# Three small VectorE operations of the norm groups are issued one iteration later, and GpSimd's Newton steps with them

### What is the reference?

```python
def _layernorm(x, axis=-1, eps=1e-05):
    m = jnp.mean(x, axis=axis, keepdims=True)
    v = jnp.var(x, axis=axis, keepdims=True)
    return (x - m) / jnp.sqrt(v + eps)

xn = _layernorm(x)                      # x: 8 x 1024 x 256
def step(W, inp):                       # the memory, a scan over 1024 steps
    xt, vt = inp                        # vt = xn @ Wkv[256:].T + bkv[256:]
    y = xt @ W.T
    gW = scale * ((y - vt).T @ xt)
    return W - eta * gW, y
s = scan(step, W0, xn)
g = silu(experts(xn))                   # softmax router, top 6 of 16, 256 x 256 each
out = x + s * g
```

### What does the change do?

`guesses` of the groups from 4 on leave the end of VectorE's iteration, where they stood behind `weights_total`, and go into the next iteration, behind the residual and `mark` and ahead of `choose` and `silu`. The three Newton steps of these groups move one iteration on as well. No operation is added or dropped.

```diff
 EARLY_NORMS = 3
+
+LATE_NORMS = EARLY_NORMS + 1
@@ gpsimd
-                for n in range(EARLY_NORMS + 1, len(NORM_GROUPS)):
+                for n in range(LATE_NORMS, len(NORM_GROUPS)):
                     for i in range(NEWTON_STEPS):
-                        if STATS_ITER[NORM_GROUPS[n][1] - 1] + i == k:
+                        if STATS_ITER[NORM_GROUPS[n][1] - 1] + 1 + i == k:
                             newton_step(n, i)
@@ vector
                     residual(k)
                 for g in group_after(k, MARKED):
                     mark(g)
+                for n in range(LATE_NORMS, len(NORM_GROUPS)):
+                    if STATS_ITER[NORM_GROUPS[n][1] - 1] + 1 == k:
+                        guesses(n)
 
                 for g in routed:
                     choose(g)
@@
                 for g in routed:
                     weights_total(g)
-                for j in fresh:
-                    if j + 1 == NORM_GROUPS[NORM_GROUP_OF[j]][1]:
-                        guesses(NORM_GROUP_OF[j])
```

### What did one profiled run look like?

How to read it: one execution, slowest core, us unless ns; L and a number is a source line. 1 busy time by engine, 2 the same in 40 slices (tenths; PEclk the granted TensorE clock), 3 DMA queues, 4 the chain that set the end, 5 groups by cost and what they waited for, 6 DMA issues and landing times.

```text
span 281.1 us, 9502 instructions; the slowest of 8 cores (277.5 to 281.1 us)
## 1 busy us (share of the span) xinstructions
PE 262.2 (93%) x2849; PEld 254.3 (90%) x2849; DVE 233.1 (83%) x1094; ACT 152.6 (54%) x612; POOL 195.6 (70%) x488
## 2 busy tenths in 40 slices
PE   7698879999999999999999999999999999999880
PEld 7597868999999999999999999999999999999760
DVE  3677789989898989898998889898988796868874
ACT  1374545565655566656566665556665656564101
POOL 3112489778579876787778857987678767675684
PEclk9979999999999999999999999999999999999996
DMA  5799600000000000000000000000000000000000
GB/s 148 214 344 345 240 1 3 0 2 5 0 12 3 12 2 12 1 14 2 1 12 3 12 2 12 2 12 2 13 2 12 2 1 12 2 12 3 9 12 19
DMA packets 4369, 10.67 MB, mean 38 GB/s; under 512 B 864, under 2 KB 2912, under 8 KB 3424
## 3 DMA queue, kind: packets, MB, share of 16 engines
q1 hardware_dynamic: 4320, 10.07, 11.1%
HBM read 9.02 MB, written 1.05 MB: 36 GB/s over the span
## 4 chain that ended last, share of the span: by engine, by line
PE 78%; DVE 8%; issue 4%; POOL 4%; DMA 3%; ACT 1%; SPq 1%; POOLq 0%; DVEq 0%; ACTq 0%
PE e_bank L1279 26%; PE chain_bank L1245 8%; PE chain_bank L1259 6%; PE t_bank L1159 4%; PE factor_bank L1222 4%; PE power_bank L1197 4%; PE power_bank L1208 4%; PE factor_bank L1216 4%; DMA state_raw<-state_t 3%; PE chain_bank L1253 3%; PE eighth_bank L1230 2%; PE gram_bank L1185 2%; PE gram_bank L1186 2%; PE gram_bank L1188 2%; PE eighth_bank L1236 2%
## 5 line engine op out<-in xcount | busy, mean ns | idle before, releaser
L1279 PE MATMUL e_bank<-w_hi,xt_hi 128*128 128x256 f16 x256 | 67.2, 273 | 2.1 <-DVE prod L865 2.0
L1279 PE MATMUL e_bank<-w_hi,xt_lo 128*128 128x256 f16 x256 | 65.7, 273 | 0.0
L1279 PE MATMUL e_bank<-w_lo,xt_hi 128*128 128x256 f16 x256 | 64.4, 273 | 0.5 <-POOL w_lo L351 0.5
L404 POOL TENSOR_TENSOR pair<-prod 128x256 f32<-128x256 f32 x64 | 46.6, 728 | 25.2 <-DVE prod L865 25.2
L386 POOL TENSOR_TENSOR xt_lo<-xt,xt_hi 128x256 f16<-128x256 f32 x63 | 42.3, 672 | 15.4 <-ACT xt L564 12.9
L558 ACT ACTIVATE xt_hi<-t_bank 128x256 f16<-128x256 f32 x63 | 24.2, 384 | 47.4 <-PE t_bank L1159 47.4
L865 DVE TENSOR_TENSOR prod<-e_bank,gate 128x512 f32<-128x512 f32 x64 | 43.5, 680 | 0.3 <-issue 0.2
L1245 PE MATMUL chain_bank<-state_vr,xt 128*128 128x80 f32 x256 | 41.9, 260 | 0.3 <-DVE state_vr L856 0.3
L551 ACT ACTIVATE xs<-x_all,shift,root 128x256 f32<-128x256 f32 x64 | 38.0, 595 | 5.6 <-DVE shift L749 5.4
L1245 PEld LDWEIGHTS chain_bank<-state_vr,xt 128*128 128x128 f32 x256 | 38.0, 191 | 0.7 <-DVE state_vr L856 0.5
L1279 PEld LDWEIGHTS e_bank<-w_hi,xt_hi 128*128 128x128 f16 x256 | 33.1, 131 | 3.6 <-DVE prod L865 3.4
(11 more groups left out here) (131 smaller groups left out, 808.7 us busy)
## 6 DMA issues: line engine op xcount, KB each, us to landing
x_all<-x_rows SPq DMA_DIRECT2D x7, 1024.0 KB, 16.6
out_rows<-z_sum SPq DMA_DIRECT2D x15, 64.0 KB, 1.7
x_all<-x_rows SPq DMA_DIRECT2D x2, 256.0 KB, 3.5
x_all<-x_rows SPq DMA_DIRECT2D x1, 512.0 KB, 6.8
w_raw<-experts SPq DMA_DIRECT2D x1, 512.0 KB, 10.5
state_raw<-state_t SPq DMA_DIRECT2D x1, 80.0 KB, 9.6
out_rows<-z_sum SPq DMA_DIRECT2D x2, 32.0 KB, 1.5
bias_eta<-bias SPq DMA_DIRECT2D x1, 24.5 KB, 7.6
```

The source lines that it names most:

```text
L404: nc.gpsimd.tensor_tensor(pair[:, j % 3].rearrange("p e c -> p (e c)"), prod[:, j % 3, 0:half].rearrange("p e c -> p (e c)"), prod[:, j % ...
L1279: ins = nc.tensor.matmul(bank[:, own, :], x, w[:, own, :], start=(piece == 0), stop=(piece == PIECES - 1), skip_group_check=True)
```

### What were the times without the change?

| | |
|---|---|
| time, median of 3 runs | 282.72 us (282.59 to 282.89) |
| profiled execution, its own time | 282.86 us |
| span of its slowest core | 281.1 us |
| spans of the 8 cores | 277.5 to 281.1 us |
| TensorE busy | 262.2 us, 93% |
| VectorE busy | 233.1 us, 83% |
| GpSimd busy | 195.6 us, 70% |
| ScalarE busy | 152.6 us, 54% |

### What did the forecast say?

TensorE was taken to set the pace in the steady stage, with VectorE a close second. From 282.7 us, 2.6 us saved and 0.5 us given back made 280.6 us, range 279.6 to 282.3, with a 0.80 chance of faster.

### What happened to the run time?

Faster: a run takes 1.2% less time than it did.

The change made the kernel faster: 279.25 us (278.0 to 280.38) against 282.65 us in the same series, a ratio of 0.9876 with a 95% interval of 0.9835 to 0.9918. That is 3.4 us, where 2.1 had been forecast. The profiled execution after took 280.38 us, its slowest core 278.6 us.

A forecast was written before the change was run, and what follows sets the result against it.

The forecast's parts named there:

- the groups of eight pay in their old place: Steady stage: guesses ahead of the next residual make it 0.44 us late, once per group of eight, 2.6 us at most.
- 0.5 us given back in the new place: Behind the next residual, guesses overrun VectorE's idle time by 0 to 0.48 us; 0.05 to 0.1 us per group returns.
- group 4 taken as neutral: At the start, moving group 4's guesses and Newton steps was taken to change nothing.
- The later Newton steps: Risk in the crowded first iterations: group 4's later Newton steps on GpSimd hold up a normalization by half a microsecond.
- The rival: Whole 0.48 us overrun reaches TensorE six times, 2.9 us, and a normalization is held up: 283.5 us; slower given 0.07.

### Why was the prediction right in its direction and wrong in its size?

**The main cause.** In their old place the guesses ran beside GpSimd operations that made them slow, and the slow guesses delayed the factors that TensorE needs. The change ends this, for 3.4 us less: from the residual of iteration 3 to that of iteration 63 some 1.6 us of it are group 4's and some 1.7 the groups of eight's. With nothing moved, but with the intermediates of the guesses in PSUM, the guesses of a group of eight took 0.52 us instead of 1.03, the stage from iteration 8 to 50 fell from 159.26 to 157.74 us (the change has 157.64), and the whole took 0.9923 of its time. In iteration 3, beside GpSimd's two multiplications of 512 columns (2.05 us together), the guesses of four columns took 1.87 us. The Trainium skill, page "SBUF — State Buffer", section "Who interferes with whom", says that VectorE and GpSimd share one pair of SBUF ports as an exclusive lock, held for a whole instruction, and that a `tensor_scalar` in a two-port mode can take it; the trace agrees, as the stretched guesses end 0.02 to 0.03 us behind a GpSimd operation (39.36 and 39.34; 176.41 and 176.38), and an operand in PSUM removes the stretch.

**Right: the groups of eight pay in their old place.** The forecast counted 0.44 us at each of six places, 2.6 us at most. It overlooked that the iteration behind a late one was shorter (3.68 us instead of 3.75), so a place cost 4.19 - 3.75 - 0.07 = 0.37 us net, that the first place lost only 0.13 and gave back 0.07, and that the sixth cost 0.2 to 0.5, depending on the core. With these groups alone moved the kernel took 1.68 to 2.07 us less from iteration 3 to 63, depending on the core.

**Wrong: 0.5 us given back in the new place.** At the groups of eight nothing came back: the interval is 3.76 us, the next 3.74. The forecast let the guesses take up to 1.03 us again. They took 0.54, as GpSimd was idle beside most of them (from 176.03 to 177.37 us, with the guesses from 175.85 to 176.39), which fits the 0.55 us that VectorE idled there. That the forecast's sum for the groups of eight, 2.6 - 0.5 = 2.1, lies near what they gave is therefore luck: two errors cancel.

**The step that failed: group 4 taken as neutral.** The forecast put group 4, at the start, at nothing, and gave neither a row nor a reason. Group 4 alone, moved, saves 1.6 us from iteration 3 to 8 and made the kernel 0.9936 times as long. That covers the 1.3 us by which the forecast fell short (3.4 against 2.1), and it is why the time of 279.25 us came out below the forecast's lowest, 279.6. The group of four ran beside larger GpSimd work than any group of eight and cost four times as much as one of them.

**At the start both halves of the change are needed.** Moving the Newton steps alone left iterations 3 to 8 at 23.05 us, moving the guesses alone at 22.96, both gave 21.33. GpSimd's first factor, which TensorE needs to go on, stood behind a Newton step, one operation of which VectorE's high weight parts blocked: 1.51 us with the guesses alone moved, but also 1.44 us in the kernel before, against 0.2 unblocked. Before, the late residual hid this; with the guesses out of the way TensorE came earlier and waited 1.2 us for that factor. With the Newton steps moved as well the factor stands ahead of them, and the wait is gone. The later Newton steps, named in the forecast as a risk, were in fact what let the gain through. No normalization was held up: from 40 to 80 us ScalarE shows no wait for GpSimd after the change.

**The rival** was that VectorE's overrun reaches TensorE in the new place of the groups of eight, and that the later Newton steps hold up a normalization, for 283.5 us. Neither happened: the state update followed the residual by 1.90 us, as in an iteration without guesses.

### What carries over to other kernels?

When a small VectorE operation takes two to six times what it takes elsewhere in the same trace, look at what GpSimd does in that moment: if their ends coincide, the price is of the neighbour and not of the queue, and the operation becomes cheap where GpSimd is idle or with an operand in PSUM. Price a moved operation by its rows at each of its places, the start included, since the same three instructions cost 0.5, 1.0, 1.2 and 1.9 us here. And ask what stands next in line once a wait is gone: at the start the gain of VectorE's move came through only when GpSimd's had been made as well.

### What was not expected of the hardware?

A blocked operation shows in this profile as a longer busy time, not as a wait: VectorE's 128x4 operation on `int32` showed 0.97 us in iteration 3 and 0.17 us elsewhere, GpSimd's 128x4 operation 1.41 us beside VectorE's `w_hi` and 0.23 us elsewhere. So neither the busy shares nor the list of waits names the blocker; only the two timelines side by side do. The blocking goes both ways: VectorE holds up GpSimd as well, there through both of its `w_hi` operations (GpSimd's from 39.51 to 40.92 us, VectorE's two from 39.55 to 40.83). The forecast had no term for this.
